# Output projection and second layer norm of the first six images moved between the fourth scores, in a vision block kernel

## What was changed

For the fourth batch only, TensorE now does: the first half of the rotated scores, the denominators of the third batch, the second half, the output projections of groups 0 and 1 (they wait for the second normalisation instead of the third), the unrotated scores, the output projections of groups 2 and 3, the denominators of the fourth batch, and the attention. Groups 0 and 1 are projected into PSUM bank 6, groups 2 and 3 into bank 4, so the fourth attention (bank 6) waits for the residuals of groups 0 and 1, and the first query/key product (bank 4) for that of group 3. The transposes of group 0 no longer stand inside the attention, the unread products are gone, and two query/key products go ahead of the last two output projections. VectorE does the residual of group 4 before the layer norm of group 3 is applied. On GpSimd the fourth low half of the output experts' weights is made one step later, behind the last probabilities.

```diff
         NOP = (NB - 1) * BI * S // R
-        OPB = [(4 + g // 2, g % 2 * D) if g < NOP else (1, (g - NOP) * D) for g in range(G)]
-        D_ORDER = [("turn", 0), ("turn", 1), ("turn", 2), ("gate", 0), ("gate", 1), ("gate", 2), ("qk", 0), ("out", 4),
-                   ("out", 5), ("qk", 1), ("turn", 3), ("qk", 2), ("qk", 3), ("turn", 4), ("qk", 4), ("turn", 5),
+        NAHEAD = (NB - 2) * BI * S // R
+        OPB = [((6, 4, 1)[g // 2], g % 2 * D) for g in range(G)]
+        D_ORDER = [("turn", 0), ("turn", 1), ("gate", 0), ("turn", 2), ("gate", 1), ("gate", 2), ("qk", 0), ("qk", 1),
+                   ("out", 4), ("out", 5), ("qk", 2), ("turn", 3), ("qk", 3), ("turn", 4), ("qk", 4), ("turn", 5),
                    ("qk", 5), ("gate", 3), ("qk", 6), ("gate", 4), ("gate", 5)]
...
-        OE_LO_AT = [9, 13, 23, 25]
+        OE_LO_AT = [9, 13, 23, 26]
...
             residual(3)
+            residual(4)
             ln_apply(1, 3)
-            residual(4)
             residual(5)
...
-            def keep_clock(n, bank):
-                pe.wait_ge(sm["w2hi_ready"], 1)
-                for _ in range(n):
-                    pe.matmul(ps[:, bank, :], w2hi[:, 0, 0:P], w2hi[:, 0, 0:512], start=True, stop=True)
-            def scores(b, kind):
+            def scores(b, kind, between=None):
...
                     ins.then_inc(sm["s_ps"], 1)
+                    if t == 0 and between is not None:
+                        between()
...
             def attend(b):
...
+                if b == NB - 1:
+                    pe.wait_ge(sm["h1_ready"], NAHEAD)
                 for ii in range(BI):
...
-                    if b == NB - 1 and ii == 2:
-                        turn_x2(0)
...
             def out_proj(g):
                 if g < NOP:
                     pe.wait_ge(wout_in, 16)
-                    pe.wait_ge(sm["yT_ready"], NB - 1)
+                    pe.wait_ge(sm["yT_ready"], NB - 2 if g < NAHEAD else NB - 1)
...
             for b in range(NB):
-                scores(b, 0)
-                if b:
-                    denominators(b - 1)
-                scores(b, 1)
-                if b == NB - 1:
-                    out_proj(0)
-                    out_proj(1)
+                if b < NB - 1:
+                    scores(b, 0)
+                    if b:
+                        denominators(b - 1)
+                    scores(b, 1)
+                    attend(b)
+                else:
+                    scores(b, 0, lambda: denominators(NB - 2))
+                    for g in range(NAHEAD):
+                        out_proj(g)
+                    scores(b, 1)
+                    for g in range(NAHEAD, NOP):
+                        out_proj(g)
                     denominators(b)
-                    for g in range(2, NOP):
-                        out_proj(g)
-                attend(b)
+                    attend(b)
...
             def qk2_job(n):
                 if n == 0:
-                    pe.wait_ge(sm["h1_ready"], 2)
+                    pe.wait_ge(sm["h1_ready"], NOP)
                 elif n == 1:
-                    pe.wait_ge(sm["h1_ready"], NOP)
+                    pe.wait_ge(sm["yT_ready"], NB - 1)
...
             pe.wait_ge(sm["w2lo_ready"], 4)
-            keep_clock(2, 0)
             for kind, n in D_ORDER:
                 if kind == "turn":
-                    if n:
-                        turn_x2(n)
-                        if n < GI:
-                            keep_clock(1, 0)
+                    turn_x2(n)
...
                 elif kind == "out":
-                    if n == NOP:
-                        keep_clock(2, 1)
                     out_proj(n)
```

## What the kernel has to compute

```python
h = tok(x)                                            # quantised patches @ ternary weight
# attention, 16 heads of 16
num = exp(einsum('bhqd,bhkd->bhqk', q_rot, k_rot) * scale)
den = sum(exp(einsum('bhqd,bhkd->bhqk', q, k) * scale), -1, keepdims=True)
attn = where(causal, num / den, 0)
h = h + (einsum('bhqk,bhkd->bhqd', attn, v) ...) @ Wout + bout
# feed-forward on xn = layernorm(h), 8 heads of 64, 8 experts
q, k, gates = xn @ w_q, xn @ w_k, sigmoid(xn @ w_gate)
gm = one_hot(argmax(gates)) * gates
values = einsum('bhne,ehdk,bnd->bhnk', gm, value_experts, xn)
out = softmax(causal(q * SCALE @ k.T)) @ values
h = h + einsum('bhne,ehkd,bhnk->bhnd', gm, output_experts, out).sum(1)
```

## The kernel as it stood

| | before |
|---|---|
| median of 3 runs | 239.49 us (238.84 to 241.21) |
| profiled execution: its own time | 238.19 us |
| profiled execution: span | 236.1 us |
| TensorE matmul busy | 207.6 us (88%), 2074 instructions |
| TensorE weight load busy | 195.5 us (83%) |
| VectorE busy | 160.1 us (68%) |
| ScalarE busy | 97.5 us (41%) |
| GpSimd busy | 78.0 us (33%) |
| granted TensorE clock, mean | 1.00 |
| chain that ended last | TensorE 71%, VectorE 12%, GpSimd 5%, DMA 4%, issue 4% |

### One profiled run, no edit

How to read it: one execution, slowest core, us unless ns; L and a number is a source line. 1 busy time by engine, 2 the same in 40 slices (tenths; PEclk the granted TensorE clock), 3 DMA queues, 4 the chain that set the end, 5 groups by cost and what they waited for, 6 DMA issues and landing times.

```text
span 236.1 us, 5028 instructions
## 1 busy us (share of the span) xinstructions
PE 207.6 (88%) x2074; PEld 195.5 (83%) x2074; DVE 160.1 (68%) x268; ACT 97.5 (41%) x177; POOL 78.0 (33%) x78
## 2 busy tenths in 40 slices
PE   0154869999996999999999999999979999999994
PEld 0033749999785679999999999999879999999994
DVE  1679897862886787712246726647967979998872
ACT  3677849956774135673510715317220040100000
POOL 1161699000476252040273765607920000000000
PEclk9999999999999999999999999999999999999999
DMA  6999000000000002015049960500410201000002
GB/s 194 258 318 384 10 0 4 0 3 0 3 6 3 3 1 90 3 42 160 7 139 235 234 239 0 180 0 1 135 46 3 89 26 67 0 0 3 0 0 103
DMA packets 5598, 17.64 MB, mean 75 GB/s; under 512 B 997, under 2 KB 1832, under 8 KB 5320
## 3 DMA queue, kind: packets, MB, share of 16 engines
q1 hardware_dynamic: 5576, 17.32, 24.1%
HBM read 16.66 MB, written 0.67 MB: 73 GB/s over the span
## 4 chain that ended last, share of the span: by engine, by line
PE 71%; DVE 12%; POOL 5%; DMA 4%; issue 4%; POOLq 1%; SPq 1%; ACT 1%; DVEq 0%
PE ps L257 18%; PE ps L259 18%; PE ps L258 18%; DMA xp<-x_rows 4%; PE ps L1236 4%; PE ps L1395 4%; PE ps L1443 2%; POOL oelo L517 2%; DVE rden L935 2%; PE ps L1279 2%; DVE stat L812 1%; PE ps L1254 1%; DVE amax L783 1%; PE ps L1266 1%; PE ps L1293 1%
## 5 line engine op out<-in xcount | busy, mean ns | idle before, releaser
L1071 DVE TENSOR_TENSOR gx<-maskb,oT 128x1184 fp32r<-128x1184 uint8 x32 | 43.8, 1398 | 5.1 <-PE ps L259 5.1
L1035 DVE COPY_PREDICATED vT<-maskb,ps 128x592 f32<-128x592 uint8 x28 | 23.3, 832 | 28.5 <-PE ps L259 28.5
L257 PE MATMUL ps<-x2hi,velo 128*128 128x296 f32 x128 | 39.5, 308 | 0.0
L257 PE MATMUL ps<-gx,oelo 128*128 128x296 f32 x128 | 38.5, 301 | 0.0
L259 PE MATMUL ps<-gx,oehi 128*128 128x296 f32 x128 | 38.3, 299 | 0.0
L259 PE MATMUL ps<-x2hi,vehi 128*128 128x296 f32 x128 | 38.2, 298 | 0.0
L258 PE MATMUL ps<-gx,oehi 128*128 128x296 f32 x128 | 38.1, 298 | 0.0
L258 PE MATMUL ps<-x2lo,vehi 128*128 128x296 f32 x128 | 38.0, 297 | 0.0
L257 PEld LDWEIGHTS ps<-x2hi,velo 128*128 128x128 f32 x128 | 24.1, 188 | 0.1
L258 PEld LDWEIGHTS ps<-x2lo,vehi 128*128 128x128 f32 x128 | 24.2, 189 | 0.0
L258 PEld LDWEIGHTS ps<-gx,oehi 128*128 128x128 f32 x128 | 24.1, 189 | 0.0
(11 more groups left out here) (149 smaller groups left out, 492.3 us busy)
## 6 DMA issues: line engine op xcount, KB each, us to landing
veraw<-value_w SPq DMA_DIRECT2D x8, 512.0 KB, 4.3
oeraw<-output_w SPq DMA_DIRECT2D x8, 512.0 KB, 4.0
maskb<-mask_rows SPq DMA_DIRECT2D x8, 296.0 KB, 7.6
xp<-x_rows SPq DMA_DIRECT2D x6, 336.0 KB, 8.9
wqraw<-w_qkv SPq DMA_DIRECT2D x1, 1280.0 KB, 13.2
w2raw<-w_qkgate SPq DMA_DIRECT2D x1, 1088.0 KB, 15.4
tw<-tok_weight SPq DMA_DIRECT2D x1, 768.0 KB, 7.4
out<-yo SPq DMA_DIRECT2D x4, 148.0 KB, 1.9
```

What stands on the lines that cost most here:

```text
L257: pe.matmul(o, llo, rhi, start=start, stop=False)
L1035: dve.copy_predicated(by_half(vT[:, c, 0:T]), by_half(maskb[:, c * NE + e]), ps[:, VB[n % 2]:VB[n % 2] + 2, 0:HALF]).then_inc(sm["sel_read ...
L1071: dve.tensor_tensor(gx[:, k % NGR].rearrange("p a b t -> p a (b t)"), bcast(maskb[:, k], 1, 2), oT[:, c].bitcast(F32), ALU.mult).then_inc( ...
```

## Timing with the edit

The edit hardly moved the run time (+0.5%).

| | before | after |
|---|---|---|
| median | 239.19 us (20 runs, 237.49 to 241.74) | 239.95 us (20 runs, 238.46 to 241.69) |
| profiled execution: its own time | 238.19 us | 240.21 us |
| profiled execution: span | 236.1 us | 237.5 us |
| TensorE matmul busy | 207.6 us | 208.8 us |
| VectorE busy | 160.1 us | 161.6 us |

The ratio of after to before is 1.005 (95% interval 1.0028 to 1.0072): the change made the kernel slower by about 1.2 us.

The account below looks back on a forecast made before the run. The prediction took TensorE to bound the kernel almost everywhere. It summed -1.5 us (last probabilities) and +1.3 us (later query/key stage) to -0.2 us on 239.49 us: 239.3 us, range 237.3 to 240.9.

Parts of the forecast that it names:

- The sum: Whole kernel: -1.5 us from the last probabilities and +1.3 us from the query/key stage, -0.2 us on 239.49 us.
- The granted clock: TensorE after the stop before the first query/key product: a lower clock could also give 241.2 us; given little, no separate chance.
- The stop of 2.3 us before the first query/key product: TensorE stands still from about 85.1 us, as bank 4 needs group 3's residual, not before about 87.4 us.
- The schedule of the stage: Query/key stage of the fourth batch: ends 1.0 to 1.5 us later, although it lost its unread products.
- The products behind them are dense: Behind residuals 4 and 5 and the last transposes, about 1.1 us late, TensorE's products follow densely.
- The gain on the last probabilities: GpSimd swap near 172.72 us: probabilities end near 168.5 to 170.5, before TensorE needs them at 171.2; 1.5 us gained.
- Two query/key products ahead of the last output projections: Products of 0.83 us each go first, so the projections end near 91.0 us for 89.9; what follows about 1.1 us late.
- The six unread products: Dropped from TensorE around the output projections and transposes: 2.3 us busy, but overlapped and partly put into waits.

## Review

### Why the prediction was wrong: it priced the new stop as time alone, and the clock from one execution

**The main cause.** The output projections of groups 2 and 3 moved into PSUM bank 4, which the first query/key product also writes. That product so waits for the residual of group 3, which VectorE does only behind a reciprocal of 2.0 us and a normalisation. TensorE stands still for 1.97 us there, and the granted clock falls to half. Two kernels show that the time is lost here: with only the stop filled by nine unread products the ratio to the kernel before went from 1.005 to 0.996, and with groups 2 and 3 in bank 5 for bank 4, which cut the stop to 1.07 us, it went to 0.997. Both are about 2 us below the changed kernel, give or take 1 us. The changed kernel never kept its clock through (0 of 20 executions; 12 of 35 of the kernel before did), and its mean was 0.987 for 0.9935. Where the mean clock was about the same, the two kernels were level: 239.3 us for seven executions of the changed kernel at 0.991 to 0.993, 239.5 us for 16 of the kernel before at 0.993. So the loss is a lower clock more often. That the stop is what lowers it is not shown as firmly as that the stop costs time (see what stays open, below).

Point by point:

- *The sum (-0.2 us, 239.3 us): wrong.* Measured are 239.95 us and a ratio of 1.005 (1.0028 to 1.0072), so slower by about 1.2 us. The time lay inside the range of 237.3 to 240.9 us, but the forecast went the other way, by a hair, where the measured difference is clear.
- *The granted clock, put at nothing in the sum ("The clock was 1.00 throughout, also after 1.57 us of standing still, so I give that little"): this is the step that failed.* It was read from one execution of the kernel before. Others of the same kernel had a mean of 0.993 (16 of 35) and took 239.5 us for 238.1 us at 1.00, 1.4 us more: the kernel before lost its full clock in most executions already. In the profiled execution of the changed kernel the 12 query/key products behind the stop started 0.25 us apart for 0.14, 1.3 us lost. The term was missing from the sum and should have stood in it. By the Trainium skill, "TensorE: Matmul & The Clock Gate", section "What's actually happening", the array runs at 1.2 or 2.4 GHz by how busy it has been of late, and where that is judged relative to the kernel differs from run to run. These runs agree: 1.00 in some executions of a kernel and 0.993 in others.
- *The stop of 2.3 us before the first query/key product: right.* It was 1.97 us. The cause named, bank 4 and the residual behind the reciprocal, was right too.
- *The schedule of the stage, 1.0 to 1.5 us later: the number fits, for the wrong reason.* The profiled stage took 1.65 us longer (31.17 to 32.82 us). About 1.3 us of this are the clock. The other 0.3 us are a balance: among others, the stop of 1.97 us and the wait of 0.90 us came, the wait of 1.57 us and the unread products went. The prediction had the last reciprocal start at 84.4 us; it started at 83.64. The last output projections were to end near 91.0 us; with VectorE's next residual at 91.55 they came later than that, but only since the products ahead of them ran at half the clock.
- *"The products behind them are dense": wrong.* The prediction put nothing behind the last output projections but their delay. TensorE waited another 0.90 us before the transposes of group 3, where the kernel before had no wait, since VectorE now applies the layer norm of group 3 only behind the residual of group 4, and that one needs the late output projections. VectorE's old order was not tried alone.
- *The gain on the last probabilities, 1.5 us: right in cause, the size depends on the clock.* The wait of 1.49 us went away and came back when only this part was undone. But the low half, now later, runs beside two mask products of VectorE, which took 4.48 us for 3.05, and a selection behind them held TensorE up for 0.36 us: 1.1 us net, as time alone. With this part undone the clock fell once more behind the old wait in the profiled execution, and the median of all executions rose by 3.1 us, the ratio, without the five slowest of 12, by about 0.4%; so the gain can also be larger than 1.5 us. The Trainium skill, "SBUF — State Buffer", section "Who interferes with whom", says that a VectorE instruction with two inputs in SBUF contends with a GpSimd one that reads SBUF, and the one that comes second is blocked. The trace agrees: one of the mask products took 3.17 us, the same product 1.37 us where GpSimd was idle.
- *Two query/key products ahead of the last output projections, a cost of 1.1 us: may be right, not settled.* With the old order of the products put back alone (one ahead, bank 4 and the stop kept) the ratio to the kernel before was 1.0008 (0.9972 to 1.0044) for 1.005, 1.0 us less, and the wait of 0.90 us was gone; the intervals overlap.
- *The six unread products, counted as a small gain: putting them back doesn't undo the loss, but their part in the clock is open.* In their old places in the changed kernel they gave a ratio of 1.0085 (1.0055 to 1.0114), no faster, with the mean clock at 0.985. Taken from the kernel before, they left its mean clock at 0.9855 for 0.992, as low as the changed kernel's, and the time showed no clear difference (1.000, 0.9962 to 1.0038).

In the profiled execution another 0.70 us were lost ahead of the second attention's first product, behind a weight transfer that landed late and held up ScalarE's exponentials. The profiled executions of the kernels with the stop filled and with bank 5 don't have it, the one with the low half back has 0.44 us of it. Whether it belongs to the change or to the execution was not tested.

What stays open is what makes the clock fall: the stop, the missing unread products, or the thin stretch of transposes ahead of the stop, where TensorE was busy for 2.9 of 4 us. In the profiled changed kernel it fell at the end of the stop. But with the stop filled it had already fallen when the filling began, with the old order of the products it fell ahead of the stop, and in the kernel before without its unread products it fell between 84 and 86 us with no such stop. Also open is how the 2 us that another bank gives back are split between the wait and the clock.

### What to carry to other kernels

When a change moves an accumulation to another PSUM bank, list which product writes that bank next and what it now has to wait for; here one bank number made a stop of 1.97 us out of one of 1.07. Price a stop of TensorE of 1 to 2 us with the lower clock behind it (here 1.3 to 1.4 us for one fall), and take the clock from many executions, as a profile that shows 1.00 may be the exception (here 12 of 35). Ask the same of an order changed on another engine: with one residual moved ahead of a norm on VectorE, TensorE waited 0.90 us further on. On an engine beside VectorE, ask what the moved instruction will now run next to.

### What the runs showed of the hardware that was not expected

- The same kernel, unchanged, had a mean granted clock of 1.00 in 12 executions, 0.993 in 16 and less in 7 of 35, at medians of 238.1 and 239.5 us, and at 241.0 to 243.2 us.
- A stretch at the lower clock can fall on unread products: nine of them in the stop took 3.62 us at half the clock, and the wanted products behind them started 0.14 us apart, for 0.25 us without the nine. In that execution the stage still got no shorter, as they ended 1.7 us after the residual that TensorE waited for.
- VectorE and GpSimd slowed each other. Beside a low half on GpSimd of 2.38 us one mask product of VectorE took 3.17 us for 1.37 us. Beside a mask product the last probabilities took 2.20 us (kernel before), with none beside them 1.18 us (kernel after). The first two lines below are of before, a pair that ran beside the low half for under 0.5 us, and one product alone; the third is of after.

```profile
168.57 3.05 DVE L1071 TENSOR_TENSOR gx<-maskb,oT 128x1184 fp32r<-128x1184 uint8 x2
...
175.99 1.37 DVE L1071 TENSOR_TENSOR gx<-maskb,oT 128x1184 fp32r<-128x1184 uint8 x1
```

```profile
L1072 DVE TENSOR_TENSOR gx<-maskb,oT x5: 1374/1392/3174, 171.0 to 183.8; 128x1184 fp32r<-128x1184 uint8 x5
```

The last line gives the shortest, median and longest duration in ns of the mask products of after between 160 and 184 us.
